# Graph attention on one core: the transposed selection built by ACT from broadcast rows, deeper buffers for sums and messages

## What was changed

ACT now builds the transposed selection itself. The relative destinations are written to DRAM once; in each round SP loads 512 of them into all 128 partitions (256 KB) into one of four row buffers. ACT takes the absolute value with its own partition number as bias, in place, and then Relu, into the buffer that PE used to fill by transposes and ACT by a copy. The PSUM banks that this frees hold a second set of sums, and there are four message buffers instead of two. The selections are built three rounds ahead instead of five. In the update, the bias row goes into PSUM with one product for both node tiles, as do the residual rows, ahead of the weights; the four products of the up projection and their Gelu take one slot each instead of two, and two chunks of them share a bank.

```diff
         def sp_between(sp, n):
             if n == 3:
+                sp.wait_ge(s_rel, AT.no + 1)
+                sp.dma_start(dst_dram.rearrange("(k p) e -> p k e", p=P), AT.rel).then_inc(s_dst_out, 16)
                 sp_table(sp, AT)
+                sp.wait_ge(s_dst_out, 16)
...
-                "zt": 6, "zt_sb": 6, "up_a": 7, "up_sb_a": 7, "up_b": 8, "up_sb_b": 8,
-                "down": 9, "y": 9, "keep": 10, "stats1": 10, "z1": 11,
+                "zt": 6, "zt_sb": 6, "up": 7, "up_sb": 7,
+                "down": 8, "y": 8, "keep": 9, "stats1": 9, "z1": 10,
...
-            def node_product(u, tiles, weights, acts, row, *plus):
-
-                last = None
-                for t in tiles:
-                    o = u.bank(1)[:, t * P:(t + 1) * P]
+            def node_product(u, weights, acts, row, *plus):
+
+                o = u.bank(1)
+                pe.matmul(o, ones_f[0:1, :], row.unsqueeze(1).to_broadcast([1, u.t, D]), start=True, stop=True)
+                for a in plus:
+                    pe.matmul(o, ident[:, :], a, start=False, stop=True, skip_group_check=True)
+                for t in range(u.t):
                     for k, (w, act) in enumerate(zip(weights, acts)):
-                        pe.matmul(o, act[:, t * P:(t + 1) * P], w, start=k == 0, stop=False)
-                    last = pe.matmul(o, ones_f[0:1, :], row, start=False, stop=False)
-                    for n, a in enumerate(plus):
-                        last = pe.matmul(o, ident[:, :], a[:, t, :], start=False, stop=n == len(plus) - 1)
+                        last = pe.matmul(o[:, t * P:(t + 1) * P], act[:, t * P:(t + 1) * P], w, start=False,
+                                         stop=k == len(weights) - 1, skip_group_check=True)
                 return last
...
+            def gelu(u):
+                for k in range(UPS):
+                    if k % 2 == 0:
+                        act.wait_ge(*u.done("pe", f"up{k + 1}"))
+                    act.activation(u["hid"][:, k * u.cols:(k + 1) * u.cols], u.chunk(k), ACT.Gelu, bias=b_up[l][:, k:k + 1]
+                                   ).then_inc(u.sem("act"), 1)
...
-        ATT_BANK = ((0, 1), (2, 3), 4)
-
-        def sums_of(j):
-            return bank[:, ATT_BANK[2] + j // 2, j % 2 * 256:j % 2 * 256 + MW]
+        SPREAD_BANK, SUM_BANK = (2, 3), (4, 5, 0, 1)
+
+        def sums_of(r, j):
+            return bank[:, SUM_BANK[r % 2 * 2 + j // 2], j % 2 * 256:j % 2 * 256 + MW]
...
         def sp_attention(sp, l):
+            k0 = l * AT_QUADS
             update = Updates(sp, l, sp_update(sp, l))
+
+            def load_rows(k, r):
+                if not (isinstance(k, int) and k < ROW_SLOTS):
+                    sp.wait_ge(Z.selt, k0 + k - ROW_SLOTS + 1)
+                sp.dma_start(dst_rows[:, r % ROW_SLOTS, :], dst_dram[bass.ds(k * QUAD, QUAD), :].rearrange("q e -> (q e)")
+                             .partition_broadcast(P)).then_inc(Z.rows[r % ROW_SLOTS], 16)
...
-            def copy_t(k, r):
-                act.wait_ge(Z.selt, k0 + k + 1)
+            def distance_t(k, r, count):
+
+                act.wait_ge(Z.rows[r % ROW_SLOTS], 16 * (k0 // ROW_SLOTS + count))
+                act.activation(dst_rows[:, r % ROW_SLOTS, :], dst_rows[:, r % ROW_SLOTS, :], ACT.Abs, bias=own[:, 0:1]
+                               ).then_inc(Z.dist_t, 1)
+
+            def select_t(k, r):
+                act.wait_ge(Z.dist_t, k0 + k + 1)
                 if not (isinstance(k, int) and k < SELT_SLOTS):
                     act.wait_ge(Z.qe, k0 + k - SELT_SLOTS + 1)
-                act.activation(sel_t[:, r % SELT_SLOTS, :, :], bank[:, ATT_BANK[0][r % 2], :].rearrange("p (j e) -> p j e", j=QUAD),
-                               ACT.Copy).then_inc(Z.selt_sb, 1)
+                act.activation(sel_t[:, r % SELT_SLOTS, :, :].rearrange("p j e -> p (j e)"), dst_rows[:, r % ROW_SLOTS, :], ACT.Relu,
+                               scale=-1.0, bias=1.0).then_inc(Z.selt, 1)
+
+            def build(k, r, count, step, first):
+
+                distance_t(k, r, count)
+                distance(k, r, step, first)
+                select_t(k, r)
+                select(k, r)
...
             def sums(k, r):
                 pe.wait_ge(Z.msg, k0 + k + 1)
+                pe.wait_ge(Z.sel, k0 + k + 1)
                 for j in range(QUAD):
-                    if j % 2 == 0 and not (isinstance(k, int) and k < 1):
-                        pe.wait_ge(Z.added, (k0 + k - 1) * QUAD + j + 2)
-                    pe.matmul(sums_of(j), sel[:, r % SEL_SLOTS, j, :], msg[:, r % 2, j, :],
-                              start=True, stop=True).then_inc(Z.sum, 1)
+                    if j % 2 == 0 and not (isinstance(k, int) and k < 2):
+                        pe.wait_ge(Z.added, (k0 + k - 2) * QUAD + j + 2)
+                    m = pe.matmul(sums_of(r, j), sel[:, r % SEL_SLOTS, j, :], msg[:, r % MSG_SLOTS, j, :], start=True, stop=True)
+                    if j % 2 == 1:
+                        m.then_inc(Z.sum, 2)
```

More of the change, by code:

```diff
@@ L54 @@
 SELT_SLOTS = 4
+ROW_SLOTS = 4
+MSG_SLOTS = 4
 GROUP = 4
@@ L86 @@
 SPAN = QUADS // 2
-ARENA = (2 * KV_SLOTS * D + (SEL_SLOTS * QUAD + QUAD + SELT_SLOTS * QUAD) * P + 2 * QUAD * D + 2 * QUAD * (MW + 3 * HEADS)
-         + UNIT * (4 * D + 2 * P + FF + 3 * D))
+ARENA = (2 * KV_SLOTS * D + (SEL_SLOTS + 1 + SELT_SLOTS + ROW_SLOTS) * QUAD * P + 2 * QUAD * D + MSG_SLOTS * QUAD * MW
+         + 2 * QUAD * 3 * HEADS + DUO * (4 * D + 2 * P + FF + 3 * D))
 LAG = 3
@@ L140, in gnn_kernel @@
         es_start_dram = dram("es_first_edge", [ES.steps], I32)
+        dst_dram = dram("at_relative_dst", [AT.steps, AT_EDGES])
         xcur = sb("x_stream", [P, NT, D])
@@ L151, in gnn_kernel @@
         minus_past = sb("minus_past", [P, 2])
+        own = sb("own_number", [P, 1])
         half_neg = sb("minus_half", [P, UNIT])
@@ L259, in gnn_kernel @@
         dist = area.take(QUAD * P).rearrange("p (j n) -> p j n", j=QUAD)
+        dst_rows = area.take(ROW_SLOTS * QUAD * P).rearrange("p (k e) -> p k e", k=ROW_SLOTS)
         sel_t = area.take(SELT_SLOTS * QUAD * P).rearrange("p (k j e) -> p k j e", k=SELT_SLOTS, j=QUAD)
         prod = area.take(2 * QUAD * D).rearrange("p (k j d) -> p k j d", k=2, j=QUAD)
-        msg = area.take(2 * QUAD * MW).rearrange("p (k j c) -> p k j c", k=2, j=QUAD)
+        msg = area.take(MSG_SLOTS * QUAD * MW).rearrange("p (k j c) -> p k j c", k=MSG_SLOTS, j=QUAD)
         att = area.take(2 * 3 * QUAD * HEADS).rearrange("p (k i c) -> p k i c", k=2, i=3)
@@ L330, in gnn_kernel @@
         s_again = sem("rows_gathered_in_order")
+        s_dst_out = sem("relative_dst_written")
         s_wprep = sem("weights_mixed")
@@ L502, in dve_prepare @@
             dve.tensor_scalar(node_mask[:, :], node_id_i, float(N), None, ALU.is_lt)
+            dve.tensor_copy(own[:, :], node_id_i[:, 0:1])
             for i in range(2):
@@ L1356, in bank, with chunk @@
                 return bank[:, UPDATE_BANKS[self.b][side], 0:self.cols]
+            def chunk(self, k):
+                return bank[:, UPDATE_BANKS[self.b][(k // 2 + 1) % 2], k % 2 * self.cols:(k % 2 + 1) * self.cols]
             def nodes(self, buf, lo=0, hi=D):
@@ L1482, in transposes, with up @@
                 last.then_inc(u.sem("pe", part), 1)
-            def node_product(u, tiles, weights, acts, row, *plus):
-                last = None
-                for t in tiles:
-                    o = u.bank(1)[:, t * P:(t + 1) * P]
+            def node_product(u, weights, acts, row, *plus):
[4 more added lines that the diff above has]
+                for t in range(u.t):
                     for k, (w, act) in enumerate(zip(weights, acts)):
-                        pe.matmul(o, act[:, t * P:(t + 1) * P], w, start=k == 0, stop=False)
-                    last = pe.matmul(o, ones_f[0:1, :], row, start=False, stop=False)
-                    for n, a in enumerate(plus):
-                        last = pe.matmul(o, ident[:, :], a[:, t, :], start=False, stop=n == len(plus) - 1)
-                return last
[L1496 to L1500, removed]
+                        last = pe.matmul(o[:, t * P:(t + 1) * P], act[:, t * P:(t + 1) * P], w, start=False,
+                                         stop=k == len(weights) - 1, skip_group_check=True)
+                return last
+            def up(u):
+                for k in range(UPS):
+                    pe.matmul(u.chunk(k), w_up[l][:, k * P:(k + 1) * P], u["t"], start=True, stop=True).then_inc(u.sem("pe"), 1)
             def down(u):
-                return node_product(u, range(u.t), [w_down[l][:, k, :] for k in range(UPS)],
+                return node_product(u, [w_down[l][:, k, :] for k in range(UPS)],
                                     [u["hid"][:, k * u.cols:(k + 1) * u.cols] for k in range(UPS)], rows_l[l][0:1, 1, :],
@@ L1519, in stages @@
                     pe.wait_ge(*u.done("act", "aggt_sb"))
```

(67 more changed lines are left out.)

## The program it belongs to

```python
q = (xp @ Wq[l] + bq[l]).reshape(n, H, HD)          # n = 6250, H = 8, HD = 16
k = (xp @ Wk[l] + bk[l]).reshape(n, H, HD)
v = (xp @ Wv[l] + bv[l]).reshape(n, H, HD)
att = jnp.einsum('ehd,ehd->eh', q[dst], k[src]) / scale
att = clip(att, -50, 50)
ex = jnp.exp(att - m[dst])
s = segment_sum(ex, dst)
msg = v[src] * (ex / s[dst])
aggr = segment_sum(msg, dst)
x = x + (aggr @ Wo[l] + bo[l])
h = gelu(layernorm(x) @ W1[l] + b1[l])              # 128 -> 512
x = x + (h @ W2[l] + b2[l])                         # 512 -> 128
```

## Where the time went without the edit

| | |
|---|---|
| median of three runs | 2918.76 us |
| the profiled execution's own time, and its span | 2909.66 us, 2907.8 us |
| PE busy | 2277.7 us (78%) |
| DVE busy | 2095.3 us (72%) |
| ACT busy | 1830.2 us (63%) |
| POOL busy | 1772.2 us (61%) |
| queue of the gathers | 223.04 MB, 27.2% of 16 DMA engines' span |
| queue of the plain transfers | 108.23 MB, 12.3% |
| share of the chain that ended last | POOL 28%, PE 22%, issue 21%, DVE 17%, ACT 6%, DMA 3% |

### One profiled run, no edit

One profiled execution on the slowest core, in us unless ns is written; L12 is line 12 of the kernel. 1 busy time (PEld: TensorE's weight loads), 2 busy tenths in 40 slices (PEclk: granted clock), 3 DMA queues, 4 the chain that ended last, 5 costly groups with the idle time before them and its releaser, 6 DMA issues.

```text
span 2907.8 us, 62152 instructions
## 1 busy us (share of the span) xinstructions
PE 2277.7 (78%) x14362; PEld 1877.5 (65%) x14363; DVE 2095.3 (72%) x7121; ACT 1830.2 (63%) x4585; POOL 1772.2 (61%) x1900
## 2 busy tenths in 40 slices
PE   3999967766778878788787886667888778887786
PEld 3999933345667666666566764556776667776665
DVE  5787768856787777777777775567777777777775
ACT  3767635544666756676566662547667677777673
POOL 5011035557777776676676660777777777777773
PEclk9999968768997998999999898889989999999998
DMA  5767613233343443333333330333333333333332
GB/s 152 227 193 229 191 54 117 92 99 105 108 116 114 118 116 106 104 105 107 102 105 106 102 102 22 105 105 109 112 112 112 110 113 113 113 113 112 108 113 59
DMA packets 190642, 334.52 MB, mean 115 GB/s; under 512 B 40564, under 2 KB 102330, under 8 KB 190347
## 3 DMA queue, kind: packets, MB, share of 16 engines
q0 software_dynamic: 82704, 223.04, 27.2%
q1 hardware_dynamic: 107513, 108.23, 12.3%
q10 hardware_dynamic: 130, 0.40, 0.0%
HBM read 295.96 MB, written 20.72 MB: 109 GB/s over the span
## 4 chain that ended last, share of the span: by engine, by line
POOL 28%; PE 22%; issue 21%; DVE 17%; ACT 6%; DMA 3%; DVEq 2%; SPq 1%; POOLq 0%; ACTq 0%
POOL arena L1737 28%; PE bank L842 7%; PE bank L1825 3%; DVE aggregate L1864 3%; PE bank L847 2%; ACT L1782 2%; ACT arena L1758 2%; PE bank L1511 1%; DVE arena L1872 1%; DMA arena<-kv_rows,idx_stage 1%; DVE arena L1892 1%; PE bank L1134 1%; DVE bn L1237 1%; DVE norm_stat L1622 1%; DVE norm_stat L1626 1%
## 5 line engine op out<-in xcount | busy, mean ns | idle before, releaser
L1737 POOL DMA_INDIRECT arena<-kv_rows,idx_stage x1664 | 1597.6, 960 | 666.4 <-issue 489.1
L1825 PE MATMUL bank<-arena 128*128 128x136 f32 x3328 | 622.0, 324 | 175.9 <-DVE aggregate L1864 172.7
L1816 PE MATMUL bank<-queries,arena 128*128 x3328 | 509.8, 302 | 259.2 <-DVE arena L1892 254.3
L1825 PEld LDWEIGHTS bank<-arena 128*128 128x128 f32 x3328 | 498.5, 214 | 276.1 <-DVE aggregate L1864 194.8
L1816 PEld LDWEIGHTS bank<-queries,arena 128*128 128x128 f32 x3328 | 451.4, 211 | 308.3 <-issue 307.9
L1864 DVE TENSOR_TENSOR aggregate<-bank,aggregate 128x136 f32 x1664 | 491.6, 295 | 135.1 <-issue 62.4
L1758 ACT ACTIVATE arena<-iota_n,at_negdst 128x128 f32<-128x128 f32 x1664 | 527.7, 395 | 14.3 <-issue 11.2
L1892 DVE TENSOR_TENSOR arena<-bank,arena 128x512 f32<-128x512 f32 x416 | 286.5, 689 | 292.2 <-DMA arena<-kv_rows,idx_stage 209.5
L1782 ACT ACTIVATE arena<-arena 128x32 f32<-128x32 f32 x416 | 93.5, 225 | 406.9 <-DVE arena L1916 282.4
L1801 PE MATMUL bank<-ident,arena 128*128 128x128 f32 x1664 | 277.3, 293 | 51.9 <-ACT arena L1763 41.3
L1872 DVE TENSOR_TENSOR arena<-arena 128x512 f32<-128x512 f32 x416 | 284.8, 685 | 43.8 <-ACT arena L1782 43.7
(11 more groups left out here) (269 smaller groups left out, 3039.7 us busy)
## 6 DMA issues: line engine op xcount, KB each, us to landing
arena<-in_edge_attr_dram SPq DMA_DIRECT2D x248, 256.0 KB, 3.0
arena<-kv_rows,idx_stage POOLq DMA_INDIRECT x1664
kv_rows<-arena SPq DMA_DIRECT2D x12, 512.0 KB, 3.9
kv_rows<-arena SPq DMA_DIRECT2D x24, 256.0 KB, 2.2
arena<-in_x_dram SPq DMA_DIRECT2D x12, 256.0 KB, 4.1
arena<-aggregate SPq DMA_DIRECT2D x12, 256.0 KB, 4.5
x_rows<-arena SPq DMA_DIRECT2D x12, 256.0 KB, 3.6
x_stream<-arena SPq DMA_DIRECT2D x12, 256.0 KB, 2.4
```

Source lines behind the costliest of these rows:

```text
L1737: pool.indirect_dma_start(kv[:, n, :], None, kv_dram[l], bass.IndirectOffsetOnAxis(idx_stage[:, half % 2, n:n + 1], 0)).then_inc(Z.kv_in[s ...
L1816: m = pe.matmul(bank[:, ATT_BANK[1][r % 2], j * D:(j + 1) * D], sel_t[:, r % SELT_SLOTS, j, :], q_all[:, bass.ds(tiles[j], 1), :].rearrang ...
L1825: pe.matmul(sums_of(j), sel[:, r % SEL_SLOTS, j, :], msg[:, r % 2, j, :], start=True, stop=True).then_inc(Z.sum, 1)
```

## On the chip

Change in run time: +0.36%.

The changed kernel takes 2928.17 us, the median of 22 runs (2915.17 to 2944.41), against 2917.81 us for the kernel before over 22 runs beside it (2909.63 to 2928.02). The ratio is 1.0036, with a 95% interval of 1.0022 to 1.005: slower by 0.2% to 0.5%. The forecast was 2857 us and 80% for faster.

The account below looks back on a forecast made before the run. POOL's gathers were taken to pace the long attention stages, at about 5.0 us a round. About 60 of 75 us of waits, 5 at layer ends, less 3 for writing: about 62 us off, 2857 us, range 2825 to 2915.

Parts of the forecast that it names:

- What paces each layer: Attention stages: POOL's gathers floor a round at about 5.0 us; second layer there, first layer's second half at 5.7 us.
- A chain between PE, DVE and ACT: First layer's second half: this chain slows the consumers, so removing PE's transposes (0.67 us a round) recovers about 60 us.
- ACT has room: First layer's second half: ACT gains 0.67 us per round, 42 us on top of 236 of 350, still below full.
- The table loads that the prediction hoped to save: On ACT: one Gelu slot should save some table loads; no size given.
- The update chain saves 5 us at the two layer ends: At the two layer ends, where no gather runs: the shorter update chain may save another 5 us.
- Writing the relative destinations: Added write of the relative destinations: may cost 3 us.
- The strongest way to the other side: Gathers: 256 KB more DMA per round might stretch each by 80 ns, costing 133 us, about 2990 us; slower overall 0.12.

## Review

### Why the prediction was wrong

**The main cause.** The first attention layer is paced by DVE's stream, and the avoidable part of it is that DVE stands, once per update, for the projection product, which PE makes in the same slot and behind sums that themselves wait for DVE. These waits were 61 us before the change and 69 after. Moving only that product, and the transposes that prepare its input, one slot earlier took the changed kernel from 2928 to 2849 us, and the old one to 2857, 0.9771 of its time (0.9746 to 0.9796). The change took other work off PE, the transposes of the selection, which DVE hardly waited for, and so the first layer stayed: 1120.0 us before, 1116.5 after, with DVE standing for 292 us of 1140 both times. The loss comes from elsewhere: the broadcast rows, 256 KB in each round, lengthen POOL's gathers from 956 to 971 ns in the second layer, which is at POOL's limit, and that layer went from 1046.7 to 1060.6 us. Without the row loads it took 1050.1 us, and the changed kernel 2913 us, 14.6 less by the ratios to the kernel before.

**What paces each layer: right.** That POOL sets the second layer at about 5.0 us a round, that it doesn't set the second half of the first, and that 75 us of POOL's waits for DVE were what could be had there, was all borne out: moving the projection won 52 to 53 us of the first layer and left 5 to 10 us of these waits.

**"A chain between PE, DVE and ACT", so less work on PE shortens it: the step that failed.** I read three engines at 67% to 80% as a chain in which each one's work counts, and took the 277 us of transposes for a term of it. DVE's own waits had to be read instead. They name PE's projection (61 us), ACT's Exp (35 us) and the gathers (45 us), and hardly the spread products behind the transposes (11 us, once). In the changed kernel PE was busy 95 us less from 600 to 1740 us, and the first layer won 3.5 us. With three of four transposes left out of the old kernel the first layer took 1128.8 us, no less than its 1120.0, though there the lower clock gave most of PE's load back (876.7 us of busy time in that stretch, against 894.7). After the change the wait for Exp is 14 us shorter; the deeper buffers may have done that, which was not tried. But the wait for the gathers grew by 12 us and that for the projection by 8. In the run with fewer transposes it was the same: the wait for the projection fell from 61 to 52 us, and the one for ACT's copy in the update rose from 10 to 29. DVE, freed at one place of its stream, stood at another. Whether a full relief of PE, at an unchanged clock and without ACT's added pass, would have won something was not tried.

**ACT has room: right as far as it went.** ACT's added 97 us of busy time cost little or nothing: without the row loads, but with all of ACT's passes, the kernel was at 0.9986 of the one before, with 1112.2 and 1050.1 us for the two layers against 1120.0 and 1046.7. The table loads that the prediction hoped to save were a real saving, 182 before and 94 after at 1.28 us each, 113 us of ACT's time. The wide Abs with the partition number as bias cost 712 ns, and not the 630 that I had taken from the Relu.

**The update chain saves 5 us at the two layer ends: wrong in size and sign.** The gap between the layers went from 83.9 to 88.1 us and the tail from 41.6 to 40.0 us, 2.5 us more in all. Why the gap grew was not tried. Writing the relative destinations, priced at 3 us, is lost in the scatter: the first gather came 1.1 us later, and in the six profiled executions it came at 611 to 621 us.

**The strongest way to the other side: right in kind, small in size.** I priced a stretch of 80 ns a gather by the added DMA traffic and saw no row for it. It was 15 ns in the second layer and none in the first (965 and 964 ns). Without the row loads the kernel was 14.6 us faster, more than the 10 us that the change lost. I had put 12% on slower; since the gain rested on a wrong step, a few nanoseconds per gather decided the sign. The Trainium skill, page "DMA: Bandwidth & Descriptors", section "SWDGE vs HWDGE vs iDMA", says that the descriptors of transfers issued from GpSimd are written by its cores into rings in SBUF, and that SP's transfers feed the same 16 DMA engines by another way. By that rule both kinds of transfer meet at the engines; the traces agree in so far as POOL's gather in the second layer gets longer when SP's traffic is added (956 to 971 ns) and shorter when it is taken away (959 ns). Which of the shared parts makes POOL slower no run here shows.

**Not foreseen: the clock.** The mean granted clock fell from 0.904 to 0.831 with PE's transposes gone, so more of the time was spent at the 1.2 GHz level instead of 2.4. PE had longer pauses, with 505 us of waiting for DVE ahead of the spreads against 254, while the waits ahead of the sums fell from 173 to 72. With three of four transposes left out of the old kernel it fell to 0.861. The Trainium skill, page "TensorE: Matmul & The Clock Gate", section "What's actually happening", says that the array's clock is gated by how busy PE has been and that it knows two states, 1.2 and 2.4 GHz. The traces agree in direction: with fewer transposes the clock is lower (0.831 and 0.861, against 0.904) and a spread matmul longer (332 and 321 ns, against 302). It didn't decide the outcome, since the kernel with the earlier projection is the fastest of all at 0.824 to 0.838, and it hardly explains why the wait for the projection grew from 61 to 69 us. From 800 to 1740 us the 84 wide matmuls of that product took 634 ns after and 591 before, which makes less than 4 us. With three of four transposes left out the mean clock was lower as well, and they took 523 ns and the wait fell to 52. What made it grow stays open.

### What to carry to other kernels

Where no engine is full, list what the engine that frees the bottleneck's buffers waits for, and ask of each removal whether it stands in that list. Here DVE was placed in the same slot as the PE product that it reads, and that product behind sums that wait for DVE itself: about 3 us per update, 61 in the layer. One slot of distance gave 2.3%, and taking 277 us of transposes off PE gave nothing. Added traffic was not free to an engine that issues gathers at its limit, though the DMA engines were under 60% busy.

### What the runs showed of the hardware

POOL's indirect gather of 128 rows of 1 KB took longer in the second layer with another queue busy, the one in which SP loads 256 KB per round: 956 ns on the mean at a DMA share of 0.39, 971 at 0.57 and 959 with the extra traffic away. The median gather doesn't move (946 ns in each); the mean is made by a tail, whose 95th percentile in the second layer is 952 ns before, 1226 after and 971 without the row loads. The six profiled executions agree: with the row loads the second layer took 1060.6 and 1060.8 us, without them 1045.1 to 1053.6.

The first layer doesn't show it. While POOL still waited for DVE there, a gather took 965 ns before and 964 after, at DMA shares of 0.37 and 0.53. With PE's projection product made one slot earlier and POOL at its full rate it took 975 ns with SP's row loads (the changed kernel) and 980 without (the old one). So the row loads are not the only thing that makes the tail; what else does was not looked for.

Work taken off PE came back in large part as longer matmuls. With 143 us less of transposes its busy time fell by 38 us, as the granted clock fell from 0.904 to 0.861.
